# Three changes to the handover from attention to experts and to the end of one fused layer: the place of a GpSimd power, the last expert step in halves, a second pair of banks for the last second layers

## The diff under test

GpSimd's first power of group 0 (`prepare_pool(pool, 1, 0)`) moves from behind step `qe` of body 62 to behind the last `ogs` step of body 61; both lie in the same round, with body 61's `pow` and `ogs` between them. The last four second layers (steps 32 to 35) alternate between the banks R0, R1 and O0, O1. The last expert step, its statistics, power, normalisation and store are made in two halves of two row chunks each. In TensorE's list, `ktp`, `vtp` and `turn` are each cut into two steps that stand one behind the other, so the order of the instructions stays; that list and the cut steps are left out below except for one of them.

```diff
@@ -463,7 +464,8 @@
 
         LAG = 4
         DRAINED = 6
-        INTO, OUTOF = ((P0, P1), (I0, I1)), (R0, R1)
+        LAST = B * NX - LAG
+        INTO = ((P0, P1), (I0, I1))
         PICKS = [(P0, P1)] + [(O0, O1)] * (B - 1)
 
         def moe_loads(sp):
@@ -488,9 +490,14 @@
             for g in range(B):
                 if g + 2 < B:
                     rows(g + 2)
-                sp.wait_ge(s_ln2, (g + 1) * NORM)
-                sp.dma_start(out[SEQ * g:SEQ * (g + 1), :].rearrange("(c p) n -> p c n", p=P), outrow).then_inc(s_out, 16)
-            sp.wait_ge(s_out, 16 * B)
+                if g + 1 < B:
+                    sp.wait_ge(s_ln2, (g + 1) * NORM)
+                    sp.dma_start(out[SEQ * g:SEQ * (g + 1), :].rearrange("(c p) n -> p c n", p=P), outrow).then_inc(s_out, 16)
+            last_rows = out[SEQ * (B - 1):SEQ * B, :].rearrange("(c p) n -> p c n", p=P)
+            for h in range(2):
+                sp.wait_ge(s_ln2, (B - 1) * NORM + 12 + 2 * h)
+                sp.dma_start(last_rows[:, 2 * h:2 * h + 2], outrow[:, 2 * h:2 * h + 2]).then_inc(s_out, 16)
+            sp.wait_ge(s_out, 16 * (B + 1))
 
         def prepare_pool(pool, k, g):
             if k == 1:
@@ -516,8 +523,14 @@
                 last(g - 2)
                 for k in (5, 9):
                     prepare_pool(pool, k, g)
-            for g in range(B - 2, B):
-                last(g)
+            last(B - 2)
+            for h in range(2):
+                pool.wait_ge(s_ln2, (B - 1) * NORM + 5 * (h + 1))
+                pool.tensor_tensor(st1[:, 1, 1, 2 * h:2 * h + 2], st1[:, 1, 0, 2 * h:2 * h + 2],
+                                   expo[:, 0:1].broadcast_to([P, 2]), ALU.pow).then_inc(s_pw2, 1)
+
+        def outof_banks(i):
+            return (O0, O1) if i > LAST and (i - LAST) % 2 else (R0, R1)
 
         def into(pe, i, a):
             if a == 0:
@@ -537,9 +550,13 @@
             if i == 0:
                 pe.wait_ge(s_u, 4 * BODIES)
             pe.wait_ge(s_a, i + 1)
-            for h, dst in enumerate(OUTOF):
-                if i > 0:
+            if i == LAST + 1:
+                pe.wait_ge(s_rt, (B - 1) * RT + 1)
+            for h, dst in enumerate(outof_banks(i)):
+                if 0 < i <= LAST:
                     pe.wait_ge(s_y, (i - 1) * CH + 2 * h + 2)
+                elif i > LAST + 1:
+                    pe.wait_ge(s_y, (i - 2) * CH + 2 * h + 2)
                 for c in range(2):
                     mm = pe.matmul(dst[:, 256 * c:256 * c + 256], aT[i % 4][:, (2 * h + c) * P:(2 * h + c + 1) * P],
                                    down_of(i % NX), start=True, stop=True)
@@ -687,20 +704,20 @@
                 dve.wait_ge(s_dnp, 2 * (i - LAG + 1))
             dve.tensor_tensor(aT[i % 4], sg[:, i % 2], INTO[i % 2][1][:, :], ALU.mult).then_inc(s_a, 1)
 
-        def added(dve, i):
+        def added(dve, i, chunks=range(CH)):
             g, e = divmod(i, NX)
             if e == 0:
                 dve.wait_ge(s_rt, (g + 1) * RT)
                 if g > 0:
                     dve.wait_ge(s_ln2, g * NORM)
-            for c in range(CH):
+            for c in chunks:
                 dve.wait_ge(s_dnp, 2 * i + c // 2 + 1)
                 if e > 0:
                     dve.wait_ge(s_y, (i - 1) * CH + c + 1)
-                src = OUTOF[c // 2][:, 256 * (c % 2):256 * (c % 2) + 256]
+                src = outof_banks(i)[c // 2][:, 256 * (c % 2):256 * (c % 2) + 256]
                 dve.scalar_tensor_tensor(y[:, c, :], src, wd[:, g % 2, c, e:e + 1] if e < NE else 1.0,
                                          (y if e else x1[g % 2])[:, c, :], op0=ALU.mult, op1=ALU.add).then_inc(s_y, 1)
-            if e == NX - 1:
+            if e == NX - 1 and g < B - 1:
                 dve.wait_ge(s_y, (i + 1) * CH)
                 norm_stats(dve, 1, y, s_ln2, g * NORM)
@@ -711,7 +728,7 @@
             normalise(dve, 1, outrow, y, s_ln2)
 
         def moe_vector(dve):
-            for i in range(DRAINED, B * NX + LAG):
+            for i in range(DRAINED, B * NX + LAG - 1):
                 j = i - LAG
                 if j % NX == 0 and j > 0:
                     last_norm(dve, j // NX - 1)
@@ -734,7 +751,25 @@
                             prepare_vector(dve, 10, g + 1)
                     if g == 1 and e == 0:
                         prepare_vector(dve, 10, 1)
-            last_norm(dve, B - 1)
+            base = (B - 1) * NORM
+            for h in range(2):
+                pair = (2 * h, 2 * h + 1)
+                added(dve, B * NX - 1, pair)
+                for c in pair:
+                    dve.wait_ge(s_y, (B * NX - 1) * CH + c + 1)
+                    dve.bn_stats(bn[:, 1, c, :], y[:, c, :]).then_inc(s_ln2, 1)
+                for c in pair:
+                    dve.wait_ge(s_ln2, base + 5 * h + c % 2 + 1)
+                    dve.bn_aggr(mv[:, 1, c, :], bn[:, 1, c, :]).then_inc(s_ln2, 1)
+                dve.wait_ge(s_ln2, base + 5 * h + 4)
+                dve.tensor_scalar(st1[:, 1, 0, 2 * h:2 * h + 2], mv[:, 1, 2 * h:2 * h + 2, 1], 1e-5, None,
+                                  ALU.add).then_inc(s_ln2, 1)
+            dve.wait_ge(s_out, 16 * (B - 1))
+            for h in range(2):
+                dve.wait_ge(s_pw2, B + h)
+                for c in (2 * h, 2 * h + 1):
+                    dve.tensor_scalar(outrow[:, c, :], y[:, c, :], mv[:, 1, c, 0:1], st1[:, 1, 1, c:c + 1],
+                                      ALU.subtract, ALU.mult).then_inc(s_ln2, 1)
 
         block = ctx.enter_context(nc.Block())
@@ -902,7 +937,7 @@
             scale_wo(0)
             for name, i, n in rounds(ORDER["pool"]):
                 run(name, i, n)
-                if (name, i, n) == ("qe", 0, BODIES - 2):
+                if (name, i, n) == ("ogs", 1, BODIES - 3):
                     prepare_pool(pool, 1, 0)
                 elif (name, i, n) == ("diag", 0, BODIES - 1):
                     prepare_pool(pool, 5, 0)
...
@@ -1061,10 +1099,13 @@
                     if c % 2:
                         mm.then_inc(s_pup, 1)
                 elif name == "turn":
-                    pe.wait_ge(s_on, n * 2 + i + 1)
-                    for x in range(4):
-                        mm = pe.transpose(OB[i][:, x * P:(x + 1) * P], og[:, 4 * i + x, :], ident)
-                    mm.then_inc(s_gtp, 1)
+                    k, h = divmod(i, 2)
+                    if h == 0:
+                        pe.wait_ge(s_on, n * 2 + k + 1)
+                    for x in (2 * h, 2 * h + 1):
+                        mm = pe.transpose(OB[k][:, x * P:(x + 1) * P], og[:, 4 * k + x, :], ident)
+                    if h == 1:
+                        mm.then_inc(s_gtp, 1)
                 elif name == "project":
                     if b == 0 and i == 0:
                         pe.wait_ge(s_wog, head + 1)
```

More of the change, by code:

```diff
@@ L32 @@
     "tensor": [
[L33 to L42, removed]
+        ("newton", 1, 0), ("vtp", 2, 1), ("vtp", 3, 1), ("finish", 0, 0), ("gate", 0, 1), ("finish", 1, 0),
+        ("gate", 1, 1), ("products", 0, 1), ("solve", 0, 0), ("products", 1, 1), ("write", 0, 0), ("proj", 0, 2),
+        ("read", 1, 0), ("out", 0, 0), ("proj", 1, 2), ("solve", 1, 0), ("gate", 2, 1), ("write", 1, 0),
+        ("gate", 3, 1), ("join", 0, 1), ("read", 2, 0), ("out", 1, 0), ("growx", 0, 1), ("solve", 2, 0),
+        ("proj", 2, 2), ("write", 2, 0), ("join", 1, 1), ("proj", 3, 2), ("read", 3, 0), ("ktp", 0, 2), ("ktp", 1, 2),
+        ("growx", 1, 1), ("solve", 3, 0), ("out", 2, 0), ("out", 3, 0), ("join", 2, 1), ("proj", 4, 2), ("ktp", 2, 2),
+        ("ktp", 3, 2), ("proj", 5, 2), ("growx", 2, 1), ("growt", 2, 1), ("proj", 6, 2), ("join", 3, 1),
+        ("proj", 7, 2), ("growx", 3, 1), ("turn", 0, 0), ("turn", 1, 0), ("growt", 3, 1), ("join", 4, 1),
+        ("turn", 2, 0), ("turn", 3, 0), ("project", 0, 0), ("growx", 4, 1), ("growt", 4, 1), ("project", 1, 0),
+        ("join", 5, 1), ("project", 2, 0), ("growx", 5, 1), ("growt", 5, 1), ("project", 3, 0), ("vtp", 0, 2),
+        ("vtp", 1, 2), ("newton", 0, 1),
     ],
@@ L939, in run @@
                 elif name == "ktp":
[L940 to L944, removed]
+                    k, h = divmod(i, 2)
+                    if h == 0:
+                        pe.wait_ge(s_silu, 4 * n + k + 1)
+                    src = kT[:, q] if k == 0 else qT[:, p]
+                    for c in (2 * h, 2 * h + 1):
+                        mm = pe.transpose(PB[k][:, c * P:(c + 1) * P], src[:, c * P:(c + 1) * P], ident)
+                    if h == 1:
+                        mm.then_inc(s_ktp, 1)
                 elif name == "vtp":
                     pe.wait_ge(s_silu, 4 * n + 4)
[L947 to L952, removed]
+                    k, c = divmod(i, 2)
+                    for v in range(VH):
+                        o = (c * VH + v) * P
+                        mm = pe.transpose(PB[k][:, o:o + P], vT[:, v, i * P:(i + 1) * P], ident)
+                    if c == 1:
```

(3 more changed lines are left out.)

## The program it belongs to

```python
mixed = silu(causal_conv(x @ w_qkv, conv_w))          # 16 key heads, 32 value heads of 128
z = x @ w_z
def step(state, xs):                                  # for each row of a sequence
    q_t, k_t, v_t, g_t, b_t = xs
    state = state * exp(g_t)
    delta = (v_t - einsum('bhk,bhkv->bhv', k_t, state)) * b_t
    state = state + einsum('bhk,bhv->bhkv', k_t, delta)
    return state, einsum('bhk,bhkv->bhv', q_t, state)
o = outs * silu(z)
o = o * rsqrt(mean(o * o, axis=-1) + eps) * gamma
x1 = layernorm(x + o @ w_out)
h = rmsnorm(x1) * rms_weight
w_dense = top-2 softmax weights of h @ router_w       # 8 experts
eo = (silu(h @ w_gate[e]) * (h @ w_up[e])) @ w_down[e]
y = sum_e w_dense[:, e] * eo + shared expert
out = layernorm(x1 + y)
```

## The kernel as it stood

| | before |
|---|---|
| median of 3 runs, us | 2363.65 (2362.31 to 2367.87) |
| profiled execution, its own time, us | 2362.75 |
| profiled execution, span, us | 2361.0 |
| TensorE busy | 2315.4 us, 98% |
| VectorE busy | 1968.3 us, 83% |
| ScalarE busy | 1327.7 us, 56% |
| GpSimd busy | 1178.8 us, 50% |
| mean granted TensorE clock | 0.994 |

### Its profile

The page is one execution under the profiler, slowest core; times in us unless marked ns, Lnnn a source line. Parts: engine busy times, 40 slices in busy tenths (PEclk is TensorE's granted clock), DMA queues, the critical chain, the costliest instruction groups (busy, mean ns, idle before and its releaser), DMA issues.

```text
span 2361.0 us, 53889 instructions
## 1 busy us (share of the span) xinstructions
PE 2315.4 (98%) x20046; PEld 1770.2 (75%) x20046; DVE 1968.3 (83%) x3426; ACT 1327.7 (56%) x4125; POOL 1178.8 (50%) x1198
## 2 busy tenths in 40 slices
PE   6999999999999999999999999999999999989998
PEld 3777787777877778777777777777777777776665
DVE  5888888888888888888888888888888888885665
ACT  4566556665556655566655666556665566643110
POOL 4456555565555555555555555565555555651100
PEclk9999999999999999999999999999999999999999
DMA  4111110111111111011110101101011110110000
GB/s 138 37 46 37 55 37 28 49 35 55 37 46 36 47 37 49 34 37 46 37 55 28 55 28 55 37 28 55 28 55 37 48 35 28 37 45 36 27 10 18
DMA packets 32099, 98.46 MB, mean 42 GB/s; under 512 B 4320, under 2 KB 9824, under 8 KB 31584
## 3 DMA queue, kind: packets, MB, share of 16 engines
q1 hardware_dynamic: 31840, 95.02, 11.6%
HBM read 92.39 MB, written 2.62 MB: 40 GB/s over the span
## 4 chain that ended last, share of the span: by engine, by line
PE 73%; POOL 12%; issue 10%; DVE 3%; ACT 1%; POOLq 0%; DMA 0%; SPq 0%; DVEq 0%
PE bank L935 15%; PE bank L959 8%; PE bank L1075 7%; PE bank L972 4%; PE bank L1033 4%; PE bank L532 4%; PE bank L1060 3%; PE bank L982 3%; PE bank L992 3%; PE bank L1021 3%; PE bank L1043 3%; PE bank L1059 3%; PE bank L544 2%; PE bank L1066 2%; PE bank L998 2%
## 5 line engine op out<-in xcount | busy, mean ns | idle before, releaser
L1241 DVE SCALAR_TENSOR_TENSOR conv<-bank,cw_all,conv 128x511 f32<-128x511 f32 (+2 forms) x768 | 565.6, 743 | 13.8 <-ACT conv L1130 4.6
L935 PE MATMUL bank<-xT,w_kh 128*128 128x512 f32 x1024 | 547.3, 617 | 3.0 <-ACT sqj L1152 3.0
L1277 DVE TENSOR_TENSOR N<-bank,lev 128x512 f16<-128x512 f32 x384 | 261.7, 682 | 165.2 <-PE bank L982 165.2
L1175 ACT ACTIVATE X<-bank 128x512 f16<-128x512 f32 x384 | 227.9, 594 | 164.1 <-PE bank L992 158.9
L862 POOL TENSOR_SCALAR_AFFINE_SELECT mhiT<-m32T 128x512 f16<-128x512 f32 x128 | 79.0, 640 | 482.1 <-DVE m32T L1253 482.0
L1130 ACT ACTIVATE conv<-bank,cw_all 128x512 f32<-128x512 f32 x256 | 176.0, 688 | 205.8 <-PE bank L935 205.8
L1075 PE MATMUL bank<-wo,ogT 128*128 128x256 f32 x1024 | 279.5, 396 | 0.0
L959 PE MATMUL bank<-w_kh,xT 128*128 128x256 f32 x1024 | 271.1, 388 | 0.2 <-ACT vals L1165 0.2
L1171 ACT ACTIVATE zs<-bank 128x512 f32<-128x512 f32 x128 | 76.5, 597 | 287.1 <-PE bank L959 287.1
L886 POOL TENSOR_TENSOR ms<-ms,epsq 128x8 f32<-128x8 f32 x64 | 12.8, 200 | 428.6 <-ACT og L1190 428.6
L992 PEld LDWEIGHTS bank<-N,XT 128*128 128x128 f16 x3072 | 123.2, 98 | 127.1 <-DVE N L1277 108.4
(11 more groups left out here) (170 smaller groups left out, 5589.9 us busy)
## 6 DMA issues: line engine op xcount, KB each, us to landing
egb<-rows SPq DMA_DIRECT2D x64, 512.0 KB, 3.6
ecb<-rows SPq DMA_DIRECT2D x64, 512.0 KB, 3.7
w_kh<-w_heads SPq DMA_DIRECT2D x16, 768.0 KB, 6.1
wo_raw<-w_out SPq DMA_DIRECT2D x16, 256.0 KB, 6.3
xT<-x_cols SPq DMA_DIRECT2D x4, 512.0 KB, 5.9
ecb<-x_rows SPq DMA_DIRECT2D x4, 512.0 KB, 3.7
xT<-gate_up SPq DMA_DIRECT2D x1, 2048.0 KB, 7.9
out<-og SPq DMA_DIRECT2D x4, 512.0 KB, 2.9
```

What stands on the lines that cost most here:

```text
L935: mm = pe.matmul(PB[j % 2][:, :], w[:, k, g * P:(g + 1) * P], xT[:, k, b * SEQ:(b + 1) * SEQ], start=(k == 0), stop=(k == KT - 1))
L1175: act.activation(blocks(X[:, :, :], i, 0), packed(IB[i % 2], i), ACT.Copy).then_inc(s_x, 1)
L1241: dve.scalar_tensor_tensor(conv[:, g, m:], PB[j % 2][:, 0:SEQ - m], cw_all[:, head, g * TAPS + 3 - m:g * TAPS + 4 - m], conv[:, g, m:], op ...
L1277: dve.tensor_tensor(blocks(N[:, i], i, 0), packed(IB[1 - i % 2], i), blocks(lev[:, 1 + i:2 + i, :], i, 0).broadcast_to(shape), ALU.mult).t ...
```

## A guess before measuring

Bound by waits outside TensorE's own work: body 61's round (4.5 us) and the drain (about 2.0 us), together 6.5 us, from 2363.65 to 2357.1 us, range 2354.0 to 2360.5.

## Measured

Run time stayed within half a per cent, down by 0.28%.

| | before | after |
|---|---|---|
| median of 20 runs, us | 2362.65 (2361.49 to 2367.87) | 2356.22 (2354.88 to 2361.92) |
| ratio after to before | | 0.9972, 95% interval 0.9965 to 0.9979 |
| profiled execution, its own time, us | 2362.75 | 2355.41 |
| profiled execution, span, us | 2361.0 | 2353.7 |

What follows compares the result with a forecast made beforehand.

Steps and rivals of the forecast that it cites:

- The main cause: Round of body 61: with group 0's power behind GpSimd's scalings, og is ready before TensorE asks; the round returns about 4.5 us.
- The second cost of the pause, the lowered clock: Projections behind TensorE's idle time before the transposes of og: no slow matmuls after the pause, about 1.2 us saved.
- The two terms, 3.1 and 1.2: Round of body 61 on TensorE: 3.1 us of idle removed ahead of og's transposes and about 1.2 us of slow matmuls.
- VectorE follows within a microsecond or two, so the round returns about 4.5: Round of body 61: VectorE keeps its extra statistics and normalisation but follows closely, so the round returns about 4.5 us.
- The two pairs of banks: Drain: two pairs remove three VectorE waits of 0.42 us for the second layer, 1.2 us.
- The rest of the last step: Drain, last step in halves: normalisations 0.7 us, power 0.3, store perhaps 0.2 saved, statistics 0.4 given back; drain sum 2.0.
- the last normalisations: End of the drain: halves put one pair of normalisations under the second power, 0.7 us off the final 1.38.
- the last power with its handover: End of the drain: a two-column power should cost 0.7 us where four columns cost 1.0, 0.3 us less.
- The smaller last store: End of the drain: a smaller last store saves perhaps 0.2 us.
- The shorter chains of statistics: Last step in halves: shorter chains of dependent statistics give back about 0.4 us of the gain.
- The split of the transposes: TensorE's list: the split leaves the instruction order as it was, so nothing was counted for it.
- The strongest way to the other side: Round of body 61: late power delays key norms and decay scan, VectorE becomes the limit, gain lost: 2364.5 us; slower 0.02.

## Looking back

### Why the prediction of 2357.1 us was right, and which of its terms were off

Attention runs in 64 bodies. In each, GpSimd scales the output `og`, which TensorE then transposes and projects, and VectorE makes the product `N` for TensorE's solve. Group 0 is the first 512 rows, whose layer norm is prepared while the last bodies run. The round is the way from body 60's mean-square add on GpSimd to body 62's. The drain is the stretch from the first accumulation of expert step 32 to the end.

**The main cause: GpSimd's scalings of body 61 no longer stand behind a power that waits for VectorE's statistics.** The prediction put the larger part of the gain, 4.5 us, on this step, and it holds, with 4.0 us measured. With the power alone moved, the way from body 60 to body 62 fell from 71.37 to 67.37 us and the trace from body 60 to the end from 303.82 to 299.83 us. With all but that move made, TensorE again idled 3.10 us for og. With group 0's power put between body 61's power and its scalings, the scalings came 1.4 us later than in the changed kernel and TensorE idled 1.10 us. GpSimd works in order, and a small instruction of 1.0 us that waited for another engine had held 3.9 us of work behind it (0.20, 1.64 and 2.04 us) that was ready. That og would be ready before TensorE asks also held: the scalings began at 2092.35 us, and the transposes of og at 2094.31 us followed without a wait.

**The second cost of the pause, the lowered clock: the direction was right and the size near.** The prediction counted 1.2 us for slow matmuls behind the idle time. From the first transposes of og to the transposes of v TensorE took 7.97 us before, with the granted clock at 0.50 in part of it, and 6.51 us after, at 1.00 throughout: 1.46 us. The two terms, 3.1 and 1.2, add up to 4.3; the 4.5 that went into the total equals the delay of body 61's work on GpSimd (2094.3 against 2089.8 us), and the 0.2 us between the two had no term of its own.

**"VectorE follows within a microsecond or two, so the round returns about 4.5": too high by half a microsecond, since the move made a new collision.** Once body 61's power runs on time it meets VectorE's work for group 0. The power took 2.70 us instead of 1.65 beside the residual add of 1.20 us; with that add cut to one column in 256 it took 1.65. The small add behind the statistics took 0.90 us instead of 0.17, starting just after GpSimd's first scaling; it delayed the product N, and TensorE's wait for N grew from 0.74 to 1.47 us. On TensorE the sum closes: 3.27 us less between the matmuls on N and the transposes of og, 1.46 us less at the lower clock, 0.72 us more ahead of the matmuls on N, together 4.01 us. That the small add was held by the scaling is read from the overlap in five traces (0.90 or 0.91 us where a scaling had just started) and from three in which GpSimd did nothing at that moment (0.17 us), one of them with group 0's power put between body 61's power and its scalings, where the wait for N stayed at 0.74 us. No run changed this overlap alone.

The Trainium skill, page "SBUF — State Buffer", section "Who interferes with whom", says that a VectorE instruction with two SBUF inputs contends with a GpSimd instruction that reads SBUF, that `tensor_scalar` can enter modes that take the shared ports, and that the one that comes first keeps them while the other waits. The traces agree: the add with two SBUF operands came 0.02 us ahead of the power and cost it 1.05 us, and the small `tensor_scalar` came 0.17 us behind the start of the first scaling and itself took 0.73 us longer.

**The two pairs of banks: right.** The prediction counted three waits of 0.42 us, 1.2 us together. With one pair put back in the changed kernel all three waits of 0.42 us came back and the drain took 14.62 us instead of 13.31, 1.31 more.

**The rest of the last step: right in direction, two small terms off.** The prediction gave the drain 2.0 us and it returned 2.80, 16.11 us before against 13.31 after. Beside the 1.31 us of the banks, the last normalisations fell from 1.38 to 0.73 us as counted (0.65), and the last power with its handover from 1.04 to 0.84 (0.20, counted as 0.3). The smaller last store was counted as 0.2 us and was worth 0.67: 3.58 us from the last normalisation to the end before, 2.91 after, and 3.6 with a single store put back. The shorter chains of statistics were to cost 0.4 us and cost 0.03: from the start of the last accumulations to the last power it was 3.62 us before and 3.65 after. That term had no row behind it.

**The split of the transposes: nothing, as forecast.** With TensorE's list as before and only the power moved, the way from body 60 to body 62 took 67.37 us, with the split 67.35 us.

**The strongest way to the other side did not come.** It had VectorE become the limit of the round through a late decay scan. The scan of the last body started at 2099.91 us and no wait stood before it; TensorE's waits there were two for N (1.47 and 1.37 us; 0.74 and 1.37 before) and small ones of 0.3 to 0.9 us that are found before as well. VectorE did hold TensorE 0.73 us longer, but through the small add and not through the scan.

**The total.** The misses nearly cancel, and that is luck: the round returned 0.5 us less and the drain 0.8 us more than forecast. 6.8 us in the traces from body 60 on and 6.4 us in the medians stand against 6.5 us. The measured 2356.22 us is 0.9 us below 2357.1 because the kernel before has a median of 2362.65 us in 20 runs, where the forecast started from 2363.65 us in three.

The single changes are shown by their traces and not by their medians: with the power alone moved the median was 1.4 us lower, with all but that move made 1.2 us higher, and both intervals include no change. A median here depends on how many of the executions had the lower mean granted clock. Without the power's move eight of 11 runs had 0.992 or 0.993 and took about 4 us longer than the other three; of the 21 runs of the kernel before timed beside them, three had 0.991 and took 2367.15 to 2367.35 us, the other 18 took 2361.81 to 2365.82. The lowest times, 2358.00 us with the power alone moved and 2359.51 us with all the rest, are 3.8 and 2.3 us below the lowest before, 2361.81 us, near the 4.0 and 2.8 us of the stretches in the traces. Of the eight traces two reached body 60 about 3 us later than the others, in a fill that the change leaves alone: that of everything but the power, which also lost 1.0 us more to the lowered clock, and that with group 0's power between body 61's power and scalings, whose way to body 62 was 0.9 us longer than expected. Whether this happens more often in one kernel than in another, and whether the late fill and the longer slow stretch go together, stays open.

### What to carry to other kernels

An engine that works in order passes on every wait of the instruction at its head: place a small step of another stage behind the ready work that someone is waiting for, and price the pause with the matmuls that run at the lower clock behind it. When a step is moved so that two engines now run at the same moment, look for pairs on VectorE and GpSimd that both read SBUF. In a drain, count step by step what still waits for a bank, and keep the last store small: half the bytes in it brought the end 0.67 us nearer.

### What the runs showed of the hardware

- The price of a TensorE pause is not fixed by its length. After 3.11 us of waiting for og, with a pause of 0.74 us just ahead of it, the granted clock was at 0.50 in one profile window of 2 us and parts of its neighbours, and 1.46 us were lost; after 3.10 us, in a kernel with the same instructions there and a pause of 0.75 us ahead, it was so in three windows in a row, and 2.47 us were lost. Pauses of 0.74 and 1.10 us cost 1.44 us, and behind a single one of 1.47 us the granted clock stayed at 1.00.
- With the residual add cut to one column, a gain of 1.04 us in one round was followed by a loss of 1.57 us in the next stretch, in which the granted clock was lower (0.50 against 0.81 in its slowest 4 us). The instructions there were the same; only their times had shifted.
- On GpSimd a power of two columns took 0.70 us, of four 1.01 us and of eight 1.65 us. Beside VectorE's normalisation the two-column one took 0.80 us.
- The way from the start to body 60, the same work in all eight traces, took 2056.66 to 2060.48 us. The difference arises before 100 us, where the mean granted clock varied between executions (from 57 us on 0.96 in one, 0.88 in another); the first mean-square add came at 95.32 to 99.22 us, and from there to body 60 all took 1961.2 to 1961.5 us.
